# A recommendation tower on one core: eight tables by one-hot lookup in every half, 122-column operands, loops written out

## The diff under test

Tables 21 and 25 join the six others: eight lookups in every half, and 18 gathers a tile. The kinds of halves ("first", "more", "rest") and the separate path for extra tables go away. The stationary operand of a `gram` matmul is columns 1 to 122 of a group's 128, so the dense row's slot and the five padding slots at the end are left out, and everything that reads the dots shifts by one row. The turning back transposes 122 partitions into 122 columns. The loops over halves 1 to 7 on the engines become Python loops, which write their instructions out.

```diff
+PACKED = (SPG - 1) * ROWS + TABLES
...
-HOT = [6, 8, 10, 11, 17, 19]
-EXTRA = [25, 21]
-MORE = 4
-GATHERED = [t for t in range(TABLES) if t not in HOT + EXTRA] + EXTRA[::-1]
+HOT = [6, 8, 10, 11, 17, 19, 21, 25]
+GATHERED = [t for t in range(TABLES) if t not in HOT]
...
-            with pool.Fori(1, MORE) as k:
+            for k in range(1, NHALF):
                 for t in range(2):
-                    gather(k, t, GATHERED[:NG - 1])
-            with pool.Fori(MORE, NHALF) as k:
-                for t in range(2):
-                    gather(k, t, GATHERED)
+                    gather(k, t)
...
-                        out = dots_ps[b % 2][:, m * 128:(m + 1) * 128].rearrange("p (s c) -> p s c", s=SPG)
-                        mm = nc.tensor.matmul(out[:, :, 0:COLS], group.rearrange("d s r -> d (s r)"),
+                        out = dots_ps[b % 2][0:PACKED, m * 128:(m + 1) * 128].rearrange("p (s c) -> p s c", s=SPG)
+                        mm = nc.tensor.matmul(out[:, :, 0:COLS], group.rearrange("d s r -> d (s r)")[:, 1:PACKED + 1],
                                               group[:, :, 0:COLS], start=True, stop=True)
...
-                    mm = nc.tensor.transpose(ps[:, m * 128:(m + 1) * 128],
-                                             dots[:, 2 * cp:2 * cp + 2, :].rearrange("p c g -> p (c g)"), ident[:, :])
+                    mm = nc.tensor.transpose(ps[:, m * 128:m * 128 + PACKED],
+                                             dots[0:PACKED, 2 * cp:2 * cp + 2, :].rearrange("p c g -> p (c g)"),
+                                             ident[0:PACKED, 0:PACKED])
...
                     pair(q, 1)
-                    hot(k, 5, first)
-                    for e in range(extras(kind)):
-                        extra(k, e, kind)
+                    for n in range(5, NH):
+                        hot(k, n, first)
...
-            half(0, "first")
+            half(0, True)
             pe.wait_ge(s_consts, 48)
-            with pe.Fori(1, MORE) as k:
-                half(k, "more")
-            with pe.Fori(MORE, NHALF) as k:
-                half(k, "rest")
+            for k in range(1, NHALF):
+                half(k, False)
```

More of the change, by code:

```diff
@@ L48 @@
 HOT_A = 112
-HOT = [6, 8, 10, 11, 17, 19]
-EXTRA = [25, 21]
-MORE = 4
-GATHERED = [t for t in range(TABLES) if t not in HOT + EXTRA] + EXTRA[::-1]
+HOT = [6, 8, 10, 11, 17, 19, 21, 25]
+GATHERED = [t for t in range(TABLES) if t not in HOT]
 ORDER = GATHERED + HOT
-NG, NH, NE = len(GATHERED), len(HOT), len(EXTRA)
+NG, NH = len(GATHERED), len(HOT)
 TGROUPS = [list(range(a, min(a + 4, NG))) for a in range(0, NG, 4)]
@@ L86, in first_merged, with build @@
     return sum(width(i) for i in range(cp))
[L89 to L104, removed]
+def build(nc, ids_tiles, ids_hot, dense_t, tables, w1_dense, w1_pairs, b1, w2, b2, w3, y):
     fp32, f32r, i32 = mybir.dt.float32, mybir.dt.float32r, mybir.dt.int32
@@ L118, in build @@
         ids_cast = sb("ids_cast", [128, NH * HALF], i32)
-        ids_cast_extra = sb("ids_cast_extra", [128, NE, HALF], i32)
         dense = sb("dense", [D, HALF])
@@ L143, in build @@
         ident = sb("ident", [128, 128])
-        extra_hi = [sb("extra_hi", [HOT_K, HOT_CH * D], f32r), h1_hi]
-        extra_lo = [sb("extra_lo", [HOT_K, HOT_CH * D], f32r), h1_lo]
         scrap = sb("scrap", [1, 4])
@@ L175, in build @@
         onehot_ready, hot_done = sem("onehot_ready"), sem("hot_done")
-        s_cast_extra = [sem(f"s_cast_extra{e}") for e in range(NE)]
-        extra_ready, extra_done, extra_in = sem("extra_ready"), sem("extra_done"), sem("extra_in")
         hot_in = sem("hot_in")
@@ L203, in dots_part @@
             at = t * JT + 4 * b
-            return dots[32 * s:32 * s + 32, :, at:at + 4]
+            return dots[32 * s:min(32 * s + 32, PACKED), :, at:at + 4]
         def dots_bank(b, s):
-            v = dots_ps[b % 2][32 * s:32 * s + 32, :].rearrange("p (g c) -> p c g", g=4)
+            v = dots_ps[b % 2][32 * s:min(32 * s + 32, PACKED), :].rearrange("p (g c) -> p c g", g=4)
             return v[:, s * 32:s * 32 + COLS, :]
-        def turned_tables(g, kind):
-            return [n for n in TGROUPS[g] if n < NG - extras(kind)]
         jobs = [(n % RAW, HOT_K, HOT_CH * D, hot_hi[:, n, :], hot_lo[:, n, :]) for n in range(NH)]
-        jobs += [((NH + e) % RAW, HOT_K, HOT_CH * D, extra_hi[e][0:HOT_K, :], extra_lo[e][0:HOT_K, :]) for e in range(NE)]
         jobs.append((2, 128, M1 * H2, w2_hi[:, :], w2_lo[:, :]))
@@ L220, in build @@
         jobs.append((1, 128, H1, w1d_hi[:, :], w1d_lo[:, :]))
-        TJ, NJ, FOLD = NH + NE, len(jobs), len(jobs) - 1
+        TJ, NJ, FOLD = NH, len(jobs), len(jobs) - 1
         def landed(slot, through):
@@ L243, in load_cast @@
                   .then_inc(s_cast[part], 16)
[L245 to L248, removed]
             def load_dense(half):
@@ L252, in load_dense @@
                   .then_inc(s_dense, 16)
-            sources = [tables[t].rearrange("(p c) d -> p (c d)", c=HOT_CH) for t in HOT + EXTRA]
+            sources = [tables[t].rearrange("(p c) d -> p (c d)", c=HOT_CH) for t in HOT]
             sources.append(w2.rearrange("(a p) n -> p a n", p=128))
@@ L287, in _ @@
             load_job(4)
-            load_cast_extra(0, 0)
             load_job(5)
-            load_cast_extra(1, 0)
             load_job(6)
@@ L309, in load_next @@
                 load_cast(0, k + 2)
[L311 to L315, removed]
+            for k in range(0, NHALF):
                 load_next(k)
@@ L331, in _, with gather @@
                                base=0, pattern=[[-1, 128]], channel_multiplier=1).then_inc(s_ident, 1)
-            def gather(k, t, tables_of_half):
+            def gather(k, t):
                 if k is not None:
@@ L338, in gather @@
                 pool.nop(nofuse=True)
-                for n, table in enumerate(tables_of_half):
+                for n, table in enumerate(GATHERED):
                     pool.indirect_dma_start(
@@ L344, in _ @@
             for t in range(2):
-                gather(None, t, GATHERED[:NG - NE])
-            with pool.Fori(1, MORE) as k:
+                gather(None, t)
+            for k in range(1, NHALF):
                 for t in range(2):
-                    gather(k, t, GATHERED[:NG - 1])
-            with pool.Fori(MORE, NHALF) as k:
-                for t in range(2):
-                    gather(k, t, GATHERED)
+                    gather(k, t)
         @block.tensor
@@ L373, in look_up @@
                 return mm
[L375 to L384, removed]
             def turn_drained(k, u):
@@ L390, in turn_drained, with turn @@
                 pe.wait_ge((turned_v, turned_a)[at], count * (k - 1 if u < 0 else k) + done[at])
-            def turn(k, t, first, last, kind):
+            def turn(k, t, first, last, opening=False):
                 if first == 0:
-                    pe.wait_ge(gathered[t], 16 * gathered_through(kind, k))
+                    pe.wait_ge(gathered[t], 16 * NG * (k + 1))
                 for g in range(first, last):
                     u = t * GR + g
-                    if u >= 2 or kind != "first":
+                    if u >= 2 or not opening:
                         turn_drained(k, u - 2)
-                    for m, n in enumerate(turned_tables(g, kind)):
+                    for m, n in enumerate(TGROUPS[g]):
                         mm = nc.tensor.transpose(turn_ps[u % 2][:, m * 128:(m + 1) * 128],
@@ L530, in final, with half @@
                 return mm
-            def half(k, kind):
-                first = kind == "first"
+            def half(k, first):
                 q = None if first else k - 1
@@ L542, in half @@
                         hot(k, n, first)
-                        turn(k, 0, *parts[n - 4], kind)
-                    for e in range(NE):
-                        extra(k, e, kind)
-                        if e == 0:
-                            turn(k, 0, *parts[2], kind)
+                        if n - 4 < len(parts):
+                            turn(k, 0, *parts[n - 4], opening=True)
                 else:
@@ L551, in half @@
                     pair(q, 1)
-                    hot(k, 5, first)
-                    for e in range(extras(kind)):
-                        extra(k, e, kind)
+                    for n in range(5, NH):
+                        hot(k, n, first)
                     for m in range(M1):
                         if m < len(parts):
-                            turn(k, 0, *parts[m], kind)
+                            turn(k, 0, *parts[m])
                         layer1(q, m)
-                if kind != "rest":
-                    pe.wait_ge(extra_in, k + 1)
                 gram(k, 0)
-                turn(k, 1, 0, 2, kind)
+                turn(k, 1, 0, 2)
                 if not first:
                     layer2(q, 0, 0, M1)
-                turn(k, 1, 2, 4, kind)
+                turn(k, 1, 2, 4)
                 if not first:
```

(53 more changed lines are left out.)

## The computation

```python
e = jnp.stack([tbl_0[ids[:, 0]], ..., tbl_25[ids[:, 25]]], axis=1)     # 2048 x 26 x 128
sd = jnp.einsum('bfd,bd->bf', e, dense)
ss = jnp.einsum('bfd,bgd->bfg', e, e)
z = jnp.concatenate([dense, sd, ss[:, iu, ju]], axis=1)                # iu, ju: pairs f < g
h = jnp.concatenate([z, dense], axis=1)
h = jnp.maximum(h @ W_top1 + b_top1, 0.0)                              # 607 -> 512
h = jnp.maximum(h @ W_top2 + b_top2, 0.0)                              # 512 -> 256
y = h @ W_top3                                                         # 256 -> 1
```

## The kernel as it stood

| what | value |
|---|---|
| time, median of 3 (range) | 436.41 us (432.97 to 437.9) |
| profiled execution: its time, its span | 434.26 us, 432.2 us |
| PE busy, PE weight load busy | 381.4 us (88%), 368.1 us (85%) |
| POOL busy | 297.1 us (69%) |
| DVE busy, ACT busy | 268.8 us (62%), 192.1 us (44%) |
| chain that ended last | PE 41%, POOL 29%, issue 13%, DVE 10%, DMA 5% |
| mean granted TensorE clock | 0.961 |

### One profiled run, no edit

One profiled execution on the slowest core, in us unless ns is written; L12 is line 12 of the kernel. 1 busy time (PEld: TensorE's weight loads), 2 busy tenths in 40 slices (PEclk: granted clock), 3 DMA queues, 4 the chain that ended last, 5 costly groups with the idle time before them and its releaser, 6 DMA issues.

```text
span 432.2 us, 9165 instructions
## 1 busy us (share of the span) xinstructions
PE 381.4 (88%) x3022; PEld 368.1 (85%) x3022; DVE 268.8 (62%) x847; ACT 192.1 (44%) x607; POOL 297.1 (69%) x317
## 2 busy tenths in 40 slices
PE   0738889997999999997999699997999889996987
PEld 0738779997899889987899599997899888996987
DVE  5996699264981879263971569435791639625653
ACT  2336543463336543563336343462525633373433
POOL 6777777777777677777777777777777777774000
PEclk9988999999999999998999889996999989999989
DMA  7995523312223123212241122211232122311010
GB/s 198 240 242 164 153 61 93 102 52 68 77 69 97 43 66 90 87 49 67 64 115 56 50 67 91 85 55 51 65 93 85 55 64 62 116 51 40 12 38 1
DMA packets 18121, 35.99 MB, mean 83 GB/s; under 512 B 6535, under 2 KB 9095, under 8 KB 18104
## 3 DMA queue, kind: packets, MB, share of 16 engines
q0 software_dynamic: 9920, 20.34, 17.3%
q1 hardware_dynamic: 8184, 15.45, 12.5%
HBM read 35.75 MB, written 0.01 MB: 83 GB/s over the span
## 4 chain that ended last, share of the span: by engine, by line
PE 41%; POOL 29%; issue 13%; DVE 10%; DMA 5%; ACT 1%; POOLq 0%; DVEq 0%
POOL emb L340 29%; PE hot_ps L370 16%; PE misc_ps L475 8%; PE turn_ps L401 7%; DVE dots L799 5%; DMA emb<-tbl,index 5%; DVE onehot L824 4%; PE dots_ps L420 4%; PE misc_ps L448 2%; PE misc_ps L528 1%; PE hot_ps L475 1%; PE turn_ps L475 1%; PE dots_ps L475 1%; PE misc_ps L461 1%; PE misc_ps L469 1%
## 5 line engine op out<-in xcount | busy, mean ns | idle before, releaser
L340 POOL DMA_INDIRECT emb<-tbl,index x310 | 296.3, 956 | 97.8 <-issue 94.4
L824 DVE TENSOR_SCALAR onehot<-ids_cast,row_id 125x256 fp32r<-125x256 int32 x408 | 130.8, 378 | 7.4 <-DMA ids_cast<-ids_hot 2.6
L420 PE MATMUL dots_ps<-embT 128*128 128x104 f32 x1024 | 129.6, 279 | 6.3 <-ACT embT L657 1.1
L420 PEld LDWEIGHTS dots_ps<-embT 128*128 128x128 f32 x1024 | 120.2, 191 | 15.2 <-DVE dots L799 10.6
L370 PE MATMUL hot_ps<-onehot,hot_hi 125*128 125x256 f32 x384 | 101.4, 300 | 13.9 <-DVE hot_lo L803 13.4
L370 PE MATMUL hot_ps<-onehot,hot_lo 125*128 125x256 f32 x384 | 97.3, 289 | 0.0
L657 ACT ACTIVATE dots<-dots_ps 32x104 f32<-32x104 f32 x256 | 63.8, 249 | 56.0 <-PE dots_ps L420 53.0
L370 PEld LDWEIGHTS hot_ps<-onehot,hot_hi 125*128 125x128 f32 x384 | 76.2, 198 | 14.5 <-issue 12.6
L799 DVE COPY dots<-dots_ps 32x104 f32<-32x104 f32 x256 | 65.5, 256 | 34.1 <-PE dots_ps L420 30.0
L370 PEld LDWEIGHTS hot_ps<-onehot,hot_lo 125*128 125x128 f32 x384 | 76.4, 199 | 0.0
L401 PE MATMUL turn_ps<-ident,emb 128*128 128x128 f32 x310 | 48.3, 300 | 26.5 <-DMA emb<-tbl,index 25.5
(11 more groups left out here) (118 smaller groups left out, 406.5 us busy)
## 6 DMA issues: line engine op xcount, KB each, us to landing
ids_cast<-ids_hot SPq DMA_DIRECT2D x18, 384.0 KB, 3.7
emb<-tbl,index POOLq DMA_INDIRECT x310
dots<-tbl SPq DMA_DIRECT2D x3, 448.0 KB
pairs_all<-tbl SPq DMA_DIRECT2D x3, 448.0 KB
dense<-dense_t SPq DMA_DIRECT2D x9, 128.0 KB
h<-tbl SPq DMA_DIRECT2D x2, 448.0 KB
ids_cast_extra<-ids_extra SPq DMA_DIRECT2D x5, 128.0 KB, 4.0
h<-w SPq DMA_DIRECT2D x1, 512.0 KB
```

Of the source, the lines that this page charges most:

```text
L340: pool.indirect_dma_start(emb[:, t, n * D:(n + 1) * D], None, tables[table], bass.IndirectOffsetOnAxis(index[:, t, table:table + 1], 0)).t ...
L420: mm = nc.tensor.matmul(out[:, :, 0:COLS], group.rearrange("d s r -> d (s r)"), group[:, :, 0:COLS], start=True, stop=True)
L824: out = nc.vector.tensor_scalar(onehot[0:HOT_K, n % UNITS, c, :], ids, row_id[0:HOT_K, c:c + 1], None, ALU.is_equal)
```

## Timing with the edit

Change in run time: -3.4%.

The changed kernel takes 420.8 us (median of 4 runs, 419.87 to 422.96), against 436.25 us for the kernel before (4 runs, 432.97 to 437.9). The ratio is 0.966, with a 95% interval of 0.960 to 0.973, so it is 3.4% faster. The profiled execution took 420.72 us with a span of 418.4 us; the mean granted TensorE clock rose from 0.961 to 0.988.

A forecast was written before the change was run, and what follows sets the result against it. Gathers set the seven later halves before, TensorE after, at about 48.4 us each. Those halves go from 350.0 us to 7 x 48.4 = 339 us, 11 us less, giving 425.5 us, with a range of 417 to 434 us.

The forecast's parts named there:

- The gathers are the bound before: Seven later halves: GpSimd's gathers, 1.26 us apart, set the pace; 40 a half make 50.4 us.
- The pause costs twice, once as a wait and once as a slow clock: Half 4, second tile: TensorE waits 4.17 us before the transposes, then transposes and layer matmuls run 0.99 and 1.11 us long.
- TensorE becomes the bound, at 48.4 us a half: Later halves after the change: two added lookups, 3.9 us, less four transposes, 0.5 us, make TensorE set about 48.4 us.
- 45.0 us of TensorE work: Half 4 before: its 51.31 us less the 4.17 us wait and the slow stretch's 0.99 and 1.11 us.
- 36 gathers a half take 45.4 us and come in time: Later halves after the change: the 36 gathers left need 45.4 us, within TensorE's 48.4 us.
- Operands of 122 columns count as nothing: Narrower matmul operands: counted as no gain; 0.7 us a half over 128 matmuls if each shrank in proportion.
- Written-out loops count as nothing: Loops over the seven later halves: writing them out was counted as no change in time.
- Half 0 and the tail stay: First half, already with eight lookups and 18 gathers a tile, and the tail: no change in time counted.
- The slower case: Later halves: VectorE's two more one-hot sets, 6.0 us, half delaying lookups: 51.4 us a half, 446 us; slower by over 1%: 0.09.

## Afterwards

### Why the prediction was right, and where its sum was off

The prediction forecast 425.5 us (417 to 434 us) from 436.41 us, and the kernel takes 420.8 us. The main cause is the one it named. In the later halves of the kernel before, the gathers, issued 1.26 us apart, set the pace: 40 of them make 50.4 us, and halves 3 to 7 took 50.6 us on the mean. Looking two tables up on TensorE instead of gathering them leaves 36 a half, 45.4 us, and TensorE's own work of 47.8 us sets the half. With nothing but the removed gathers put back (into a buffer that nothing reads), the kernel took 438.14 us, against 434.17 us for the kernel before on that chip; with the eight tables alone, without the narrow operands and with the loops kept, it took 423.04 us against 434.57 us.

Point by point:

- **The gathers are the bound before.** Right. The kernel before with narrow operands and written-out loops but its old tables took 435.82 us, with halves of 50.6 us, as 40 gathers a half allow. Within the kernel before, halves 1 and 2, which have 38 gathers (47.9 us), took 48.4 us each.
- **The pause costs twice, once as a wait and once as a slow clock.** Right for half 4, from which it was read, and not for every half. In that half TensorE stood still for 4.2 us and then ran 5.2 us at 0.57 of the full clock; in five of the seven later halves the clock fell so (0.50 to 0.67), and in halves 1 and 2 it stayed at 1.00. In the changed kernel the stretch has a clock of 1.00 and no wait before it. In half 4 the two together are how two added lookups of 1.92 us each could fit into a half that became 3.5 us shorter.
- **TensorE becomes the bound, at 48.4 us a half.** Right in kind, 0.6 us too long in size. Operands of 128 columns give 48.02 us and operands of 122 columns 47.81 us. The mis-sized term is "45.0 us of TensorE work" in half 4 of before: it was half 4's span less the wait and the slow stretch, but kept what else was long in that half. Its second tile's dots took 263.79 - 254.74 = 9.05 us by the chain of before, and those of the changed kernel take 162.18 - 153.46 = 8.72 us. The columns are not the reason, as with 128 of them these dots took 258.58 - 249.84 = 8.74 us; why they were longer before was not tested. The narrower operands make another 0.2 us of the 0.6 us. Over seven halves, 339 us were forecast and 335.8 us measured, 3 us of the 4.7 us by which the time lies below the forecast.

```profile
254.74 1.06 PE dots_ps L420 x8
```

- **36 gathers a half take 45.4 us and come in time.** Right. With two lookups a half cut to 2 of 16 matmuls, the halves fell to 45.30 us and stopped there, the gathers again last.
- **Operands of 122 columns count as nothing, or 0.7 us a half if a matmul shrank in proportion.** Between the two: 0.2 us a half. A dot matmul shrank by 2.5% and not by 4.7%.
- **Written-out loops count as nothing.** Right: 420.0 us with the loops put back, 420.8 us without, and 336.2 and 335.8 us for the seven halves.
- **Half 0 and the tail stay.** Wrong twice, and by luck the two nearly cancel. Half 0 became 2.2 us longer, the tail 1.8 us shorter. In half 0 of the changed kernel, TensorE finished the first tile's dots at 49.7 us, before the second tile's gathers had landed, paused 2.71 us and ran slowly; the granted clock from 55 to 60 us was 0.50, where it was 1.00 before. In the tail before, from 414 to 418 us, the clock was 0.69, and it is 1.00 from 402 to 406 us now. The clock of these two stretches does not go with the eight tables in the profiles taken: with the loops put back and all else of the change kept, TensorE paused 2.37 us at the same place in half 0 and then ran at 1.00, half 0 ended at 65.48 us, and the tail took 16.8 us with a clock of 0.62 in its first 4 us. With the eight tables alone it was 64.54 us and 16.6 us, with 0.65. What decides the clock there stays open.

TensorE's timeline of half 0 after shows the pause and the slow transposes, 2.62 us for ten:

```profile
52.44 1.09 PE L348 MATMUL turn_ps<-ident,emb 128*128 128x128 f32 x8 [2.71 <-DMA emb<-tbl,index]
53.90 2.62 PE L348 MATMUL turn_ps<-ident,emb 128*128 128x128 f32 x10 [0.38 <-ACT embT L596]
```

- **The slower case: VectorE's two more one-hot sets hold up the lookups.** It did not come about. The last three lookups of a half run as one block, 48 matmuls in 5.76 us, 0.12 us each, with no pause between them. With most of the two lookups' matmuls left out and all one-hot sets built, a half took 45.30 us, so VectorE's one-hot sets allow halves at least as short as that.

The remaining difference, about 1.7 us, is between medians and profiled executions: the spans differ by 13.8 us and the medians by 15.4 us.

### What to carry to other kernels

When an engine is 88% busy and yet another sets the pace, look for the one wait that returns at the same place in every stage, and count what a stage of the pacing engine takes (here 40 gathers at 1.26 us). Work may then be moved onto the busy engine, since its wait, and the slow clock where one follows the wait, pay for it; size the new stage by the busy engine's rows in stretches with no pause, and check how far below it the old pace lies, here 2.5 us.

### What the runs showed of the hardware

- The length of a pause alone did not decide TensorE's clock. With two gathers a tile put back, a pause of 1.88 us before a tile's transposes was followed by eight transposes in 1.82 us in place of 0.87 us, and the granted clock from 202 to 206 us was 0.57, so mostly 1.2 GHz. In the same run, pauses of 2.78, 2.11 and 2.12 us at the same place in other halves were followed by 5.2 us at 1.00, which is 2.4 GHz, and one of 2.54 us by 4.7 us at 0.50.

```profile
202.00:206.00 4.00, 3.83 (x20) 3.83 (x20) 1.98 (x6) 0.73 (x1) 2.93 (x4) 0.57 0.14 33
```

- An indirect gather of rows of 64 floats held GpSimd as long as one of 128. In the kernel with the gathers put back, the 28 short ones took 0.944 us in the median, and the 310 gathers of the kernel before 0.944 us as well. A row of the chain of that kernel:

```profile
152.00 0.94 POOL spare L302
```
